# First edge layer of a graph network: both ELUs as exponential plus rectified line

**Profile.** The page is one execution under the profiler, slowest core; times in us unless marked ns, Lnnn a source line. Parts: engine busy times, 40 slices in busy tenths (PEclk is TensorE's granted clock), DMA queues, the critical chain, the costliest instruction groups (busy, mean ns, idle before and its releaser), DMA issues. The chain is left out here.

```text
span 4355.3 us, 59893 instructions
## 1 busy us (share of the span) xinstructions
PE 3485.5 (80%) x14981; PEld 2182.1 (50%) x14981; DVE 3379.4 (78%) x10735; ACT 2372.6 (54%) x4868; POOL 2918.5 (67%) x2639
## 2 busy tenths in 40 slices
PE   5688888837775666599979999999699779687984
PEld 3466666614443556444435555555344368564331
DVE  6888888847876888665547888888688779797985
ACT  2498888813443677432337777777133346222752
POOL 1378888757773788677737888888577644362547
PEclk9999999969998888799989999999899889898997
DMA  3244444433332666444433434443344279684873
GB/s 87 87 146 146 138 137 142 138 93 102 104 104 68 203 209 205 142 124 146 139 114 104 134 127 130 132 134 115 103 126 133 94 218 273 150 196 134 280 238 117
DMA packets 463650, 621.83 MB, mean 143 GB/s; under 512 B 71541, under 2 KB 220204, under 8 KB 463308
## 3 DMA queue, kind: packets, MB, share of 16 engines
q1 hardware_dynamic: 402700, 534.09, 39.0%
q0 software_dynamic: 54912, 83.37, 8.8%
q10 hardware_dynamic: 5696, 0.55, 0.1%
HBM read 402.95 MB, written 218.46 MB: 143 GB/s over the span
## 5 line engine op out<-in xcount | busy, mean ns | idle before, releaser
L1196 PE MATMUL ps<-big,Whh 128*128 128x512 f32 x1176 | 538.0, 594 | 0.4 <-ACT big L1401 0.4
L1616 PE MATMUL ps<-big,We 128*128 128x512 f32 x800 | 355.6, 598 | 8.3 <-DVE big L1766 4.1
L1196 PEld LDWEIGHTS ps<-big,Whh 128*128 128x128 f32 x1176 | 213.3, 191 | 214.6 <-issue 211.8
L1229 POOL TENSOR_TENSOR big<-big 128x512 f32<-128x512 f32 x196 | 247.9, 1284 | 70.9 <-ACT big L1223 70.9
L605 POOL DMA_INDIRECT me<-node_tab,ix x208 | 238.7, 1147 | 70.8 <-issue 48.5
L612 POOL DMA_INDIRECT meta<-me,rank_ix x208 | 224.2, 1078 | 63.1 <-issue 60.9
L1766 DVE SCALAR_TENSOR_TENSOR big<-r2N,zN 128x512 f32<-128x512 f32 x400 | 253.9, 686 | 9.7 <-ACT zN L1677 5.6
L1214 DVE SCALAR_TENSOR_TENSOR big<-ps,bhh,hid 128x512 f32<-128x512 f32 x196 | 146.5, 747 | 141.3 <-ACT hid L1207 137.5
L1616 PEld LDWEIGHTS ps<-big,We 128*128 128x128 f32 x800 | 150.8, 191 | 195.1 <-issue 189.0
L689 PE MATMUL ps<-big,hotrow 128*128 128x256 f32 x832 | 201.7, 398 | 21.5 <-ACT hotrow L747 11.4
L1239 POOL TENSOR_TENSOR big<-big 128x512 f32<-128x512 f32 x98 | 141.5, 1464 | 109.1 <-DVE big L1234 109.1
(11 more groups left out here) (437 smaller groups left out, 10960.7 us busy)
## 6 DMA issues: line engine op xcount, KB each, us to landing
xN<-x_tab SPq DMA_DIRECT2D x196, 256.0 KB, 3.3
h_tab<-yN SPq DMA_DIRECT2D x124, 256.0 KB, 2.3
krow<-key_row SPq DMA_DIRECT2D x100, 256.5 KB, 4.2
agg<-in_xt SPq DMA_DIRECT2D x98, 256.0 KB, 3.4
big<-x_tab SPq DMA_DIRECT2D x98, 256.0 KB, 3.1
x_tab<-hid SPq DMA_DIRECT2D x98, 256.0 KB, 3.5
agg<-x_tab SPq DMA_DIRECT2D x98, 256.0 KB, 2.8
x_tab<-zN SPq DMA_DIRECT2D x98, 256.0 KB, 2.0
```

What stands on the lines that cost most here:

```text
L1196: last = nc.tensor.matmul(bank[:, :], Whh[:, l, c * D:(c + 1) * D], h, start=True, stop=not both)
L1229: nc.gpsimd.tensor_tensor(self.d[u], h[u], self.n[u], SUB).then_inc(self.dd, 1)
L1616: last = nc.tensor.matmul(MS[:, :], We[:, l * NTYPE + t, :], masked[g % 2][:, t, :], start=(t == 0), stop=(t == NTYPE - 1))
```

**Timings so far.**

- time, median of 3 runs: 4357.0 us (4352.5 to 4360.54)
- span of the profiled execution: 4355.3 us, granted TensorE clock 0.924 on average
- TensorE busy, whole span: 3485.5 us (80%)
- VectorE busy: 3379.4 us (78%)
- GpSimd busy: 2918.5 us (67%)
- ScalarE busy: 2372.6 us (54%)
- from 925 to 1410 us of the span: TensorE, VectorE, GpSimd, ScalarE busy: 357.12, 359.68, 332.29, 191.75 us of 485

**Task.**

```python
msg = jnp.concatenate([x[row], edge_attr], axis=1)           # 12500 x 256
h = jax.nn.elu(msg @ W1a + b1a) @ W1b + b1b                  # hidden width 256
summed = jax.ops.segment_sum(h, col, num_segments=n)
agg = summed / jnp.maximum(counts, 1.0)[:, None]             # mean over the edges of a node
z = jnp.concatenate([x, agg], axis=1)
return jax.nn.elu(z @ W2a + b2a) @ W2b + b2b
```

**Change tried.** Both ELUs of the stage become ScalarE's exponential and ScalarE's rectified line (a ReLU with the same bias, into a tile of its own), joined by one VectorE operation over both halves, min(exp, 1) + line. This is the ELU plus one. The surplus one is taken off behind each second product: in the set-up the column sums of Wf are formed by TensorE and subtracted from the bias of the second ELU, and the last bias is `b2b_less`, which the dense stage before it uses already. The hidden tiles in PSUM are now released by ScalarE (`exp1_d`, `exp2_d`) and no longer by VectorE.

```diff
@@ -260,6 +260,7 @@
         hid = hid2[0]
         hid3 = [sb(f"hid_c{u}", [P, 2, GR]) for u in range(2)]
         agg = [sb(f"agg{u}", [P, 2, GR]) for u in range(2)]
+        hid4 = [sb(f"hid_d{u}", [P, 2, GR]) for u in range(2)]
         r2N = [sb(f"r2N{u}", [P, J, D]) for u in range(2)]
         norm_bufs = [[[sb(f"{n}_{k}{u}", [P, J, w]) for u in range(2)] for n, w in
                       (("stats", 6), ("moments", 2), ("vareps", 1), ("rstd", 1), ("shift", 1))] for k in range(2)]
@@ -338,6 +339,8 @@
 
         ph = Phase()
         w_in, keys_in, consts, ints, floats, tp, tpe, raw_st, iot, made, wf_p, wf_c, mset, raw_out = ph.sems(14)
+        wf_s, wf_n = ph.sems(2)
+        less_wf = f3[:, 52:54]
         raw_i = big[:, 0:3, 0:P].bitcast(I32)
         raw_h = big[:, 3:7, 0:P].bitcast(I32)
         raw_f = big[:, 8:15, 0:P]
@@ -391,6 +394,8 @@
                 act.wait_ge(wf_p, 1)
                 nc.scalar.activation(Wf[:, 0, :], H[0][0][:, 0:HID], ACT.Copy)
                 nc.scalar.activation(Wf[:, 1, :], H[0][1][:, 0:HID], ACT.Copy).then_inc(wf_c, 1)
+                act.wait_ge(wf_s, 1)
+                nc.scalar.activation(less_wf[:, :], B[1][:, 0:2], ACT.Copy, scale=-1.0).then_inc(wf_n, 1)
                 for f in range(7):
                     act.wait_ge(tp, f + 1)
                     nc.scalar.activation(ef[:, f, :], PS[f % 2][:, 0:ET], ACT.Copy).then_inc(tpe, 1)
@@ -437,6 +442,9 @@
 
                 dve.wait_ge(wf_p, 1)
                 nc.vector.tensor_tensor(b0[:, 6:8], b0[:, 4:6], B[0][:, 0:2], ADD).then_inc(floats, 1)
+                dve.wait_ge(wf_n, 1)
+                dve.wait_ge(floats, 2)
+                nc.vector.tensor_tensor(b0[:, 6:8], b0[:, 6:8], less_wf[:, :], ADD).then_inc(floats, 1)
                 for j in range(J):
                     last = nc.vector.tensor_tensor(b2b_less[:, j, :], b2b_bc[:, j, :], H[1][0][:, 0:D], SUB)
                 last.then_inc(floats, 1)
@@ -445,7 +453,7 @@
                 nc.vector.tensor_copy(ix[:, IX_SRC, :], ef[:, 0, :]).then_inc(floats, 1)
                 nc.vector.tensor_copy(ix[:, IX_DST, :], ef[:, 1, :]).then_inc(floats, 1)
                 nc.vector.memset(inv_e[:, :], 1.0).then_inc(floats, 1)
-                dve.wait_ge(floats, 7)
+                dve.wait_ge(floats, 8)
 
             @block.tensor
             def _(pe):
@@ -468,6 +476,11 @@
                         for c in range(2):
                             last = nc.tensor.matmul(H[1][0][:, 0:D], ones[:, :], W2b[:, c, :], start=(c == 0), stop=(c == 1))
                         last.then_inc(wf_p, 1)
+                        pe.wait_ge(wf_c, 1)
+                        for c in range(2):
+                            for q in range(2):
+                                last = nc.tensor.matmul(B[1][:, c:c + 1], Wf[:, q, c * P:(c + 1) * P], ones[:, 0:1], start=(q == 0), stop=(q == 1))
+                        last.then_inc(wf_s, 1)
                     nc.tensor.transpose(PS[f % 2][:, 0:ET], raw_f[0:ET, f, :], ident[0:ET, 0:ET]).then_inc(tp, 1)
 
 
@@ -1864,9 +1877,9 @@
 
 
             ph = Phase()
-            (src_t, src_c, hid1_d, exp1_d, min1_d, elu1_d, same_d, scan_d, mean_d, dst_t, dst_c, hid2_d, exp2_d, min2_d, elu2_d,
+            (src_t, src_c, hid1_d, exp1_d, elu1_d, same_d, scan_d, mean_d, dst_t, dst_c, hid2_d, exp2_d, elu2_d,
              out1_d, sum1_d, st1_d, mv1_d, eps1_d, rstd_d, shift1_d, x1_d, x1_t, x1_c,
-             out2_d, sum2_d, st2_d, mv2_d, eps2_d, shift2_d, x2_d, biased_d, set_d, root_d) = ph.sems(35)
+             out2_d, sum2_d, st2_d, mv2_d, eps2_d, shift2_d, x2_d, biased_d, set_d, root_d) = ph.sems(33)
             keys_in, inv_in = ph.sems(2), ph.sems(2)
             x1_out, x2_out = ph.sems(2), ph.sems(2)
             src_in, dst_in = gat_a, gat_b
@@ -1882,6 +1895,7 @@
             r2 = [big[:, 12 + u, :].rearrange("p (j d) -> p j d", j=J) for u in range(2)]
             same = [flat(t) for t in xb]
             hid1, hidB = hid2
+            above1, above2 = hid3, hid4
             r1, x1, x2 = rN, yN, zN
             (st1, mv1, _, _, sh1), (st2, mv2, _, _, sh2) = norm_bufs
             biased = [hotrow[u][:, 0, :] for u in range(2)]
@@ -1957,7 +1971,7 @@
                     def hidden1(g):
                         u = g % 2
                         after(pe, src_c, g)
-                        after(pe, elu1_d, g - 1)
+                        after(pe, exp1_d, g - 1)
                         for h in range(2):
                             nc.tensor.matmul(H1[h][:, :], W1a[:, 0, halves[h]], xsT[u], start=True, stop=False)
                             last = nc.tensor.matmul(H1[h][:, :], W1a[:, 1, halves[h]], eaT[u], start=False, stop=True)
@@ -1975,7 +1989,7 @@
                         u = g % 2
                         after(pe, dst_c, g)
                         after(pe, mean_d, g)
-                        after(pe, elu2_d, g - 1)
+                        after(pe, exp2_d, g - 1)
                         for h in range(2):
                             nc.tensor.matmul(H2[h][:, :], W2a[:, 0, halves[h]], xdT[u], start=True, stop=False)
                             for c in range(2):
@@ -2028,7 +2042,8 @@
                         after(act, hid1_d, g)
                         after(act, scan_d, g - 1)
                         for h in range(2):
-                            last = nc.scalar.activation(hid1[g % 2][:, h, :], H1[h][:, :], ACT.Exp, bias=b0[:, h:h + 1])
+                            nc.scalar.activation(hid1[g % 2][:, h, :], H1[h][:, :], ACT.Exp, bias=b0[:, h:h + 1])
+                            last = nc.scalar.activation(above1[g % 2][:, h, :], H1[h][:, :], ACT.Relu, bias=b0[:, h:h + 1])
                         last.then_inc(exp1_d, 1)
 
                     def copy_dst(g):
@@ -2040,7 +2055,8 @@
                         after(act, hid2_d, g)
                         after(act, out1_d, g - 2)
                         for h in range(2):
-                            last = nc.scalar.activation(hidB[g % 2][:, h, :], H2[h][:, :], ACT.Exp, bias=b0[:, 6 + h:7 + h])
+                            nc.scalar.activation(hidB[g % 2][:, h, :], H2[h][:, :], ACT.Exp, bias=b0[:, 6 + h:7 + h])
+                            last = nc.scalar.activation(above2[g % 2][:, h, :], H2[h][:, :], ACT.Relu, bias=b0[:, 6 + h:7 + h])
                         last.then_inc(exp2_d, 1)
 
                     def normalise1(g):
@@ -2132,7 +2148,7 @@
                     def add_bias(g):
                         after2(dve, dst_in, g, per)
                         after(dve, sum1_d, g - 2)
-                        nc.vector.tensor_tensor(biased[g % 2], xd_flat[g % 3], flat(b2b_bc), ADD).then_inc(biased_d, 1)
+                        nc.vector.tensor_tensor(biased[g % 2], xd_flat[g % 3], flat(b2b_less), ADD).then_inc(biased_d, 1)
 
                     def residual1(g):
                         after(dve, out1_d, g)
@@ -2179,25 +2195,13 @@
                         after(dve, rstd_d, g)
                         nc.vector.tensor_scalar(veq[g % 2][:, second4], mv2[g % 2][:, :, 1], EPS, None, ADD).then_inc(eps2_d, 1)
 
-                    def less1(g):
+                    def elu1(g):
                         after(dve, exp1_d, g)
-                        nc.vector.tensor_scalar(hid1[g % 2][:, :, :], hid1[g % 2][:, :, :], 1.0, -1.0, MIN, ADD).then_inc(min1_d, 1)
-
-                    def elu1(g):
-                        after(dve, min1_d, g)
-                        for h in range(2):
-                            last = nc.vector.scalar_tensor_tensor(hid1[g % 2][:, h, :], H1[h][:, :], b0[:, h:h + 1], hid1[g % 2][:, h, :], ADD, MAX)
-                        last.then_inc(elu1_d, 1)
-
-                    def less2(g):
+                        nc.vector.scalar_tensor_tensor(hid1[g % 2][:, :, :], hid1[g % 2][:, :, :], 1.0, above1[g % 2][:, :, :], MIN, ADD).then_inc(elu1_d, 1)
+
+                    def elu2(g):
                         after(dve, exp2_d, g)
-                        nc.vector.tensor_scalar(hidB[g % 2][:, :, :], hidB[g % 2][:, :, :], 1.0, -1.0, MIN, ADD).then_inc(min2_d, 1)
-
-                    def elu2(g):
-                        after(dve, min2_d, g)
-                        for h in range(2):
-                            last = nc.vector.scalar_tensor_tensor(hidB[g % 2][:, h, :], H2[h][:, :], b0[:, 6 + h:7 + h], hidB[g % 2][:, h, :], ADD, MAX)
-                        last.then_inc(elu2_d, 1)
+                        nc.vector.scalar_tensor_tensor(hidB[g % 2][:, :, :], hidB[g % 2][:, :, :], 1.0, above2[g % 2][:, :, :], MIN, ADD).then_inc(elu2_d, 1)
 
                     def same_key(g):
                         u = g % 2
@@ -2233,7 +2237,6 @@
                         staged(k - 4, EGR, stats2)
                         staged(k - 3, EGR, shift1)
                         staged(k - 5, EGR, shift2)
-                        staged(k, EGR, less1)
                         staged(k - 4, EGR, moments2)
                         staged(k, EGR, elu1)
```

(1 more changed line is left out.)

**Effect.** The edit hardly moved the run time (-0.25%).

| | before | after |
|---|---|---|
| time, median of 14 runs each | 4359.61 us (4352.5 to 4364.62) | 4350.28 us (4340.72 to 4355.65) |
| ratio after to before | | 0.9975, 95% interval 0.9964 to 0.9985 |
| span of the profiled execution | 4355.3 us | 4353.8 us |
| first gather of the stage to first gather of the next stage | 490.1 us (920.32 to 1410.43) | 484.1 us (925.10 to 1409.16) |
| steady group of the stage | 17.38 us | 16.81 us; 18.2 us in about one group of five |

A forecast was written before the change was run, and what follows sets the result against it. A loop over TensorE, ScalarE and VectorE was taken to pace the first edge layer's groups; 0.4 us saved in some 23 groups (about 9 us), less about 2 in the set-up, net about -7: 4350 us, range 4340 to 4358.

The forecast's parts named there:

- The first ELU: Steady group's loop along the first ELU: about +1.15 us on ScalarE and -1.8 on VectorE, from 17.38 to 16.75 us.
- The second loop: Join, TensorE to second exponentials (12.1), exponentials and lines (2.3), copy (0.7), transposes and output product (1.9): longer one, 17.0 us.
- The set-up: Before the stage: the bias's small products and a wait for ScalarE stand ahead of the transposes, about 2 us lost.
- The other side: GpSimd's gathers are the true pace; long joins stretch two more per group to 1.83 us, near 4395 us; slower given 0.10.

**Why the prediction held in its total, partly by luck, and missed in two terms.**

**What set the time.** The stage is paced by a loop of dependences over three engines. Before, it closed through VectorE: the output product waited 1.46 us for the last join of the second ELU, and between ScalarE's first exponentials and that join VectorE ran without a pause. From the timeline of before:

```profile
1192.47 2.05 PE L1991 MATMUL ps<-W2b,hid 128*128 128x128 f32 x16 [1.46 <-DVE hid L2199]
...
1198.92 1.26 ACT L2031 ACTIVATE hid<-ps,b 128x512 f32<-128x512 f32 x2
...
1202.41 0.16 DVE L2180 TENSOR_SCALAR veq<-moments 128x4 f32<-128x4 f32 x1
```

The main cause of the gain is the second ELU alone: clamp and two joins (0.66 and 1.41 us) became one join of 1.22 us at the end of that loop. The two rectified lines hold back ScalarE's copy and TensorE's transposes by 1.16 us (TensorE waits 2.66 us for the copy, 1.50 before); these had room for it, as TensorE waited 1.46 us for the join behind them. In the end the loop closes through that copy and those transposes. With the second ELU changed alone the steady period fell from 17.38 to 16.87 us on average and the time to 0.9979 (0.9967 to 0.9991) of before, with nothing added to the set-up. That ScalarE now releases the hidden tiles earlier is not the cause: in the steady groups of before neither hidden product waited for VectorE.

**The first ELU: right in the sum, not told apart.** The prediction added the two ELUs up: +1.15 us on ScalarE, about -1.8 on VectorE. With the first one changed alone the period was 17.49 us and the time 1.0001 (0.9988 to 1.0014) of before. There ScalarE's two lines lie ahead of VectorE's join in the loop and cost 1.16 us (from the first exponential to VectorE's start on the ELU 2.45 us after, 1199.23 to 1201.68, and 1.29 before, 1198.92 to 1200.21); VectorE's saving behind them is 1.05 (from its start on the ELU to the next operation 1.15 us after, 1201.68 to 1202.83, and 2.20 before, 1200.21 to 1202.41). At the second ELU VectorE saves 0.8 us (2.10 before, from the clamp at 1207.69 to the end of the joins at 1209.79, and 1.30 after) and ScalarE's two lines do not hold it up: the copy behind them starts at 1207.14, and VectorE comes to the join at 1208.31.

The Trainium skill's page "ScalarE: Activation LUTs" (Rules for kernel authors) gives relu and max to VectorE rather than ScalarE, with VectorE's speed in bf16 as the reason; the tiles here are fp32. Taken as a rule for this edit it speaks against both halves. For the first ELU the runs are not against it (1.0001); for the second they are (0.9979), since what counts is which engine's work has room at that point of the loop. The same page (Table sets: the hidden batching unit) says that relu lies in every table set; the trace agrees, exponential and line follow each other 0.57 us apart (1199.23 and 1199.80) without a table load in the stage.

**The second loop: the right one, 0.19 us too long.** The prediction said that the loop through the second exponentials, the copy, the transposes and the second output product would be the longer one then, at 17.0 us. It is that loop: TensorE waits 2.66 us for the copy and no longer for the join. It takes 16.81 us, because the way from output product to second exponentials measured 11.96 us (1192.88 to 1204.84; 12.1 was taken, which held a hand-over from VectorE that is gone; without the wait ahead of it the product itself takes 1.95 us, 2.05 before) and transposes with output product 1.79 (1.9 was taken). The loop through VectorE is not much shorter: the join ends at 1209.53, 0.16 us ahead of the output product at 1209.69; before, the product followed the join by some 0.06 us. So by estimate it has 0.1 us to spare.

**Missed: TensorE's clock.** Nothing in the prediction stood for it. In about one group of five the granted clock falls at the end of the longer pause ahead of the transposes, 2.66 us, and that group takes 18.2 us, 1.4 more. Over twenty groups the mean period is 17.09 us ((1362.40 - 1020.63) / 20), so about half of the 0.57 us that a steady group gains is given back in the profiled execution. With two products without use put into the pause, which shortened the wait to 0.93 us, all steady groups took 16.81 us and the stage 476.7 us in place of 484.1.

**The set-up: right.** About 2 us was forecast for the bias's products. From the start of the first product to that of the last transposition of the set-up it took 11.1 us with the change and 8.8 without, in executions where the small products run at the same pace (timeline of TensorE):

In the trace of the change:

```profile
27.86 3.75 PE L470 MATMUL ps<-W2a,W1bT 128*128 128x256 f32 x8 [27.86 <-DVE big L440]
...
38.98 0.43 PE L484 MATMUL ps<-ident,big 104*128 104x104 f32 x1 [0.17 <-ACT ef L401]
```

In that of the kernel before with spare tiles only:

```profile
27.59 3.75 PE L463 MATMUL ps<-W2a,W1bT 128*128 128x256 f32 x8 [27.59 <-DVE big L436]
...
36.36 0.43 PE L472 MATMUL ps<-ident,big 104*128 104x104 f32 x1 [0.17 <-ACT ef L397]
```

That is 2.35 us. In both the bias's small products (128x1) took 1.71 us for eight. Where they ran faster, 0.95 and 0.96 us for eight, the same stretch took 8.8 us in a second trace of the change and 7.3 in the trace of before: 1.55 us.

**The other side did not come.** The prediction's strongest rival was GpSimd as the true pace: its gathers filled the period back to back. With a third of them left out of the kernel before, the period stayed at 17.37 us and GpSimd waited 7.2 us a group for TensorE.

**Luck in the total, and what stays open.** The total of about -7 us was called, with 4350 us, and 4350.28 was measured. That it came so close is luck in part. The forecast started from 4357.0 us, the median of three runs, while fourteen have 4359.61. And two misses ran against each other: 0.19 us a group too much for the second loop, some 4 us in 23 groups, and nothing for the long groups, which cost 7.4 us in the stage (484.1 against 476.7). Of a gain beyond 0.2% the prediction thought less likely (0.39) than of none (0.51), and the two measurements, the second with the change run once more, are 0.9975 (0.9964 to 0.9985) and 0.9974 (0.9963 to 0.9986), about 11 us.

The traces show less: 6 us in the stage against the profiled execution of before and 2 to 3 against two others with the same steady period, less the set-up's 1.6 to 2.4. Shifted tiles are not shown to be the reason: with the new tiles only allocated the ratio was 0.9995 (0.9984 to 1.0006). In part the two traces of the change understate it, as both are of its slowest run: 4355.65 us of fourteen and 4358.22 of ten, 5.4 and 7.7 us above the medians. In which stages the other runs were faster is not known. That they had fewer long groups at the lower clock is not borne out by their mean granted clocks, 0.9225 and 0.922 in the other runs of the change against 0.923 and 0.920 in the profiled ones. So the second ELU is shown as the source of the gain, and the size beyond what the traces show stays open.

**What to carry to other kernels.**

Moving work from a busy engine to an idle one pays by its place in the loop and not by busy shares: write down the loop that closes each group, and price the same edit at each place on its own (here +0.11 us in one and -0.5 in the other). An engine without gaps isn't the pace for that reason alone; take a third of its work away and look at the period. And where a shorter loop leaves TensorE one long wait in place of two short ones, look for single long groups and at the granted clock in them.

**What was not expected of the hardware.**

- The clock fell in a regular pattern: in both profiled executions of the change the same groups were long, five or six groups apart, though every group had the same 2.66 us wait. At the lower level the transposes follow each other 0.21 us apart (0.11 at the upper). The Trainium skill's page "TensorE: Matmul & The Clock Gate" (What's actually happening) says that the slow state is the default and activity releases it; the run with the filled pause agrees.
- GpSimd's gathers took between 0.94 and 1.83 us in the steady period read before, and the long ones stood in the same places of each period, so that their sum was the period, although GpSimd was not the pace. The Trainium skill's "GPSIMD Engine Reference" (Specifications) says that its SBUF interfaces are shared with VectorE and contend with two-port modes or two SBUF inputs; that the long gathers overlap VectorE's scan and clamps (1.83 us at 1203.28, beside the scan from 1203.07 on) agrees with it, but no run here took such an operation away without putting another in its place.
